# Post-norm transformer stack: the feed-forward stage as a stream of its own, three sequences in flight

## The chip, the cores and the metric

One core of one Trainium2 chip. The metric is device time in microseconds of one launch that handles all eight sequences. The kernel uses the five engines of the core: PE (TensorE, matmuls and transposes into PSUM), DVE (VectorE), ACT (ScalarE), POOL (GpSimd) and SP (SyncE), which issues all DMAs.

## The reference

Eight sequences of 512 tokens, width 128, go through four blocks, each followed by a layer norm of input plus block. All inputs are f32.

```
x = LN(x + attention0(x))    # 16 heads of 8, distance bias per head
x = LN(x + ffn(x))           # fp4 quantise-dequantise of x, then 352 gate/up: silu(gate)*up, fp4 again, down
x = LN(x + attention1(x))    # 16 heads of 8, no bias
x = LN(x + local(x))         # two layers: 8 heads of 64, window 64, rotary; then a gelu layer of 341
```

The sequences are independent of one another. Within a sequence each block needs all of the one before.

## The kernel before

A sequence is four tiles of 128 tokens. The work is cut into named steps, such as `(0, "s1", g, t, pr)` (first scores of attention 0) or `("l", 1, "wo", 0)`. Four lists of steps exist: the **front** (`front_steps`, L67: attention 0, the feed-forward stage `f`, attention 1, in this order), and the three parts of the **back**, the local block: `head_steps` (projections and rotation), `local_steps` (scores, values) and `foot_steps` (output projection and gelu layer), for layers 0 and 1.

**Order of the work.** A string of digits, written out by hand (`BOTH_ORDER`, L57), says from which list each next step is taken: 0 is the front, 1 to 3 the back. Each engine walks the same merged list in order and does its share of each step (`run_steps`, L159). So each engine's queue is fixed, and an instruction that waits holds up all that stands behind it on its engine. `program` (L363) runs three segments:

```
            run_steps(FIRST, front(FIRST, 0, 0), weights())
            with eng.Fori(0, seqs - 1) as r:
                run_steps(BOTH, front(BOTH, r, r + 1), *(part(BOTH, r, r) for part in (heads, local, foot)))
            run_steps(LAST, *(part(LAST, 0, seqs - 1) for part in (heads, local, foot)))
```

FIRST is the front of sequence 0 alone, with the weight preparation. Each of seven turns of BOTH merges the front of sequence r+1 with the back of sequence r. LAST is the back of sequence 7 alone. So two sequences are in flight.

**In a turn**, the digits put attention 0 beside local layer 0 (steps 0 to 130), then the feed-forward stage beside the end of layer 0 and the first projections of layer 1, then attention 1 beside the rest of layer 1 (from step 156).

**PSUM** is a ring of four slots of 128x1024 f32. Each step that fills PSUM takes the slot after the last (`Segment`, L127), and PE waits until the reader of the fill four before has freed it. DVE reads first scores (L915, the maxima) and local scores (L1003), ACT takes the exponentials and most copies (all at L573).

**The feed-forward stage** is a chain: DVE normalises and rounds x to fp4 (`fp4_norm` L770, `fp4_round` L759), POOL multiplies the scale back (`fp4_scale`, L481, L485), PE transposes, then L1247 makes gate and up for each tile, ACT the silu, DVE the product (L944), then DVE and POOL quantise in two halves, PE transposes (`hT`), and L1261 projects down. Its scratch (`h4`, `a4`, `s4`, `c4`, `hqT`) lies in `fbig`, which the attentions use for `qkT`, `qmT` and the probabilities. `close_block` (L865) adds the residual into `y`, takes the moments, waits for POOL's inverse root (`rsqrt`, L470), and writes `x`.

**The attention's start** is a chain too: transposed x (ACT), projection (L1181), bias (L885, DVE), split into three bf16 parts (L898 to L910 on DVE, `part0` on ACT), then 64 transposes of `aug` (L1079) on PE. The maxima's parts are cleared by POOL at `(a, "proj")`.

**The back** keeps rotated keys and queries transposed in `lqkT`, three tiles deep. DVE sums squares (L978) and rotates (L980, L989, L992), POOL takes inverse roots (L529) and the sine part (L533). L1374 is the gelu layer's last projection (`w2`), which waits for DVE's last `w1` product (L1039, `hid_ready` at L1041). `xb` is a copy of the block's input (L972). The result goes to `res`, from which SP stores it; SP loads `x_next` once attention 0 has closed.

Of the kernel before, what the change touches and what calls it, by code (L numbers as in the profile page):

```python
# [56 lines left out]
BOTH_ORDER = ("0010100010000110100012010001000010201000002100000000000210002002010200000021000202000300200202000200"  # L57
              "0000020020000300000030000330330030300000001100101000011100010201011000002000000210001020210001000200"
              "000000020002000200002000020000000200302002000020020000000303300000003000033003003033")
LAST_ORDER = ("1111111211121212122121222223222233333333111111111121212122221122222322223333333333")  # L60
# [6 lines left out]
def front_steps():  # L67

    steps = []
    for a in range(2):  # L70
        steps += [((a, "xT"), 2, True)] + [((a, "qkv", i), 3, True) for i in range(2)]
        steps += [((a, "aug", i), 4, False) for i in range(3)]
        steps += [((a, "qkT", g), 2, True) for g in range(QUADS)]
        steps += [((a, kind) + i, 1.2, True) for kind, i in attention_order()]
        steps += [((a, "aT"), 2, True), ((a, "proj"), 4, True), ((a, "norm"), 2, False)]
        if a == 0:
            steps += [(("f", "q1", i), 2, False) for i in range(2)] + [(("f", "xqT"), 2, True)]

            steps += [(("f", "gu", t), 0 if t else 8, True) for t in range(T)]
            steps += [(("f", "q2", i, half), 2.5, False) for half in range(2) for i in range(2)]  # L80
            steps += [(("f", "hT", c), 2, True) for c in range(3)] + [(("f", "down"), 4, True), (("f", "norm"), 2, False)]
    return steps
# [35 lines left out]
def interleaved(streams, digits):  # L118

    left, order = [iter(s) for s in streams], []  # L120
    for d in digits:
        order.append(next(left[int(d)]))
    assert len(order) == sum(len(s) for s in streams)
    return [(step, fills) for step, _, fills in order]
# [67 lines left out]
def build(nc, ins, out, seqs=SEQS):  # L192
    ctx = ExitStack()
    with ctx:
# [8 lines left out]
        FRONT, BACK = front_steps(), [head_steps(), local_steps(), foot_steps()]  # L203


        WEIGHTS = weight_steps()
        FIRST = Segment(interleaved([FRONT, WEIGHTS], "0" * 26 + "1000010000001" + "0" * 12 + "1001" + "0" * (len(FRONT) - 50)), [1] + [0] * (RING - 1) + [1])
        BOTH = Segment(interleaved([FRONT] + BACK, BOTH_ORDER), FIRST.after(1))
        LAST = Segment(interleaved([[]] + BACK, LAST_ORDER), BOTH.after(seqs - 1))

        assert BOTH.order.index(("l", 0, "xT")) < BOTH.order.index((0, "proj"))

# [39 lines left out]
        part0 = sb("part0", [P, T, 2, D], BF16)  # L252
# [9 lines left out]
        oT = sb("oT", [P, 2, 2, 2 * P])  # L262
# [18 lines left out]
        res = sb("res", [P, T, D])  # L281
        xTb = sb("xTb", [P, S])
        bbig = sb("bbig", [P, 9 * 1024])
# [3 lines left out]
        lqkT = bbig[:, 6144:9216].rearrange("p (c s) -> p c s", c=8)  # L287
# [38 lines left out]
        x_ready = sem("x_ready")  # L326
# [5 lines left out]
        var_ready = [sem("var_front"), sem("var_back")]  # L332
        rstd_ready = [sem("rstd_front"), sem("rstd_back")]
# [29 lines left out]
        def program(eng, weights, front, heads, local, foot):  # L363

            run_steps(FIRST, front(FIRST, 0, 0), weights())
            with eng.Fori(0, seqs - 1) as r:
                run_steps(BOTH, front(BOTH, r, r + 1), *(part(BOTH, r, r) for part in (heads, local, foot)))
            run_steps(LAST, *(part(LAST, 0, seqs - 1) for part in (heads, local, foot)))


        @block.sync
        def _(sp):
# [12 lines left out]
            load_a(y[:, 0:3, :], ins["wqkv0"].rearrange("(c p) d -> p c d", p=P))  # L385
            load_a(yb[:, 0:3, :], ins["wqkv1"].rearrange("(c p) d -> p c d", p=P))
            load_a(y[:, 3, :], ins["wo0"])
# [6 lines left out]
            load_a(part0[:].rearrange("p t s c -> p (t s c)"), ins["alibi_b"])  # L394
# [1085 lines left out]
```

## Time and profile before

| | |
|---|---|
| median of 3 runs | 2639.59 us (2635.3 to 2642.89) |
| profiled execution, own time | 2650.73 us |
| its span | 2648.9 us |
| mean granted clock of TensorE | 0.854 |
| PE busy | 1890.7 us, 71% |
| DVE busy | 1631.3 us, 62% |
| ACT busy | 1391.8 us, 53% |
| POOL busy | 719.0 us, 27% |

The span runs from the first to the last instruction; 1.8 us of the execution's own time lie around it. Busy shares are means over segments that differ. In a timeline, the bracket gives the engine's idle time before the instruction and what ended it. The granted clock is a share of TensorE's full speed, averaged over the stretch.

### The profile page before, as it was taken

To read this page: it belongs to the slowest core of one execution; us is meant where nothing else is said; L and a number is where in the kernel's file an instruction comes from. 1 tells how busy PE (TensorE), PEld (TensorE's weight loads), DVE (VectorE), ACT (ScalarE), POOL (GpSimd) and SP (SyncE) were. 2 spreads that over 40 slices of the span, in tenths; PEclk is the share of its full clock that TensorE was granted. 3 is DMA by queue.
4 is the path that set the end of the run, shared out by engine and by line. 5 is a ranking of instruction groups with operands and counts; after the bars stand their busy time and mean duration, and the time that the engine had idled before them with its cause. 6 is when DMAs were issued, how large, how long until landed. Compare 5 with 4: busy or idle time off the path is not lost.

```text
span 2648.9 us, 50345 instructions
## 1 busy us (share of the span) xinstructions
PE 1890.7 (71%) x19185; PEld 1180.4 (45%) x19185; DVE 1631.3 (62%) x2763; ACT 1391.8 (53%) x1958; POOL 719.0 (27%) x836
## 2 busy tenths in 40 slices
PE   4647596787868687695967868686776959677655
PEld 2332354444545354453544445453544536444424
DVE  6445656857577664857568575776657575685333
ACT  3425463665547554474636656475645746265323
POOL 1100413314141331514133141422315141331332
PEclk8867798898979988798978989799897989789778
DMA  3000000000000000000000000000000000000000
GB/s 112 5 0 1 1 2 5 1 6 1 5 1 2 6 2 5 1 2 5 2 5 1 6 1 5 1 2 6 2 5 1 2 5 2 0 1 5 1 1 5
DMA packets 20876, 14.76 MB, mean 6 GB/s; under 512 B 6819, under 2 KB 19469, under 8 KB 20621
## 3 DMA queue, kind: packets, MB, share of 16 engines
q1 hardware_dynamic: 20621, 11.32, 1.5%
q8 instruction: 165, 2.70, 0.4%
q14 instruction: 90, 0.74, 0.1%
HBM read 9.21 MB, written 2.10 MB: 4 GB/s over the span
## 4 chain that ended last, share of the span: by engine, by line
PE 46%; issue 16%; DVE 15%; ACT 9%; POOL 5%; DVEq 5%; POOLq 2%; ACTq 2%; DMA 0%; SPq 0%
PE ring L1079 12%; PE ring L1161 7%; ACT fbig L573 4%; PE ring L1146 3%; DVE neg_max L915 3%; PE ring L1135 3%; PE ring L1293 2%; PE ring L1290 2%; PE ring L1331 2%; PE ring L1347 2%; ACT lprob L573 2%; POOL lrn L529 2%; DVE lneg L1003 2%; POOL bbig L533 2%; PE ring L1247 2%
## 5 line engine op out<-in xcount | busy, mean ns | idle before, releaser
L573 ACT ACTIVATE fbig<-ring 128x1024 f32<-128x1024 f32 (+5 forms) x696 | 714.9, 1064 | 369.4 <-PE ring L1079 260.2
L915 DVE TENSOR_REDUCE neg_max<-ring 128x2 f32<-128x1024 f32 x512 | 606.6, 1218 | 223.5 <-PE ring L1125 122.4
L529 POOL TENSOR_TENSOR lrn<-lss,neg_half 128x16 f32<-128x16 f32 x64 | 214.5, 3352 | 364.1 <-DVE lss L983 363.7
L573 ACT ACTIVATE bbig<-ring 128x1024 f32<-128x1024 f32 x192 | 189.5, 1030 | 194.3 <-PE ring L1079 119.2
L1135 PE MATMUL ring<-fbig 51*128 51x512 bf16 (+1 forms) x1024 | 214.1, 433 | 101.1 <-ACT lprob L573 75.3
L1161 PE MATMUL ring<-fbig,v_all 128*32 128x256 f32 x4096 | 264.3, 401 | 17.2 <-ACT fbig L573 13.6
L1146 PE MATMUL ring<-fbig 51*128 51x512 bf16 (+1 forms) x1024 | 203.3, 411 | 53.3 <-ACT lprob L573 35.8
L1079 PE MATMUL ring<-identb,aug 128*128 128x128 bf16 x1536 | 132.9, 260 | 132.6 <-issue 72.8
L533 POOL TENSOR_TENSOR bbig<-bbig,rot_s 128x256 f32<-128x256 f32 x256 | 227.2, 916 | 0.0
L573 ACT ACTIVATE lprob<-ring,lneg 128x128 f32<-128x128 f32 x512 | 138.9, 383 | 108.5 <-DVE lneg L1003 107.3
L1079 PE MATMUL ring<-ident,bbig 128*128 128x128 f32 x585 | 108.6, 343 | 121.3 <-DVE bbig L992 99.1
L473 POOL TENSOR_TENSOR rstd<-mv,neg_half 128x4 f32<-128x4 f32 x48 | 54.6, 1138 | 510.9 <-DVE mv L797 510.9
L1079 PEld LDWEIGHTS ring<-identb,aug 128*128 128x128 bf16 x1536 | 119.6, 120 | 157.8 <-issue 139.9
L495 POOL TENSOR_TENSOR aug<-neg_max,zeros 128x16 bf16<-128x16 f32 x64 | 17.0, 266 | 619.0 <-DVE neg_max L915 357.5
L1161 PEld LDWEIGHTS ring<-fbig,v_all 128*32 128x32 f32 x4096 | 126.1, 114 | 123.9 <-issue 38.9
L1290 PE MATMUL ring<-wl_qkv,xTb 128*128 128x512 f32 x256 | 135.4, 662 | 28.6 <-ACTq L685 15.0
L1125 PE MATMUL ring<-alibi_d,identb 64*128 64x128 bf16 x1024 | 153.1, 230 | 0.0
L1125 PE MATMUL ring<-alibi_d,shift_id 64*128 64x128 bf16 x1024 | 148.9, 230 | 0.0
L1079 PEld LDWEIGHTS ring<-ident,bbig 128*128 128x128 f32 x585 | 88.3, 179 | 136.0 <-issue 81.8
L978 DVE TENSOR_REDUCE lss<-bbig 128x16 f32<-128x1024 f32 x64 | 77.9, 1217 | 107.3 <-ACTq L697 103.3
L1125 PEld LDWEIGHTS ring<-alibi_d,shift_id 64*128 64x128 bf16 x1024 | 104.9, 102 | 73.5 <-issue 23.3
L1135 PEld LDWEIGHTS ring<-fbig 51*128 51x128 bf16 (+1 forms) x1024 | 51.7, 99 | 169.0 <-ACT lprob L573 82.7
(159 smaller groups left out, 3500.6 us busy)
## 6 DMA issues: line engine op xcount, KB each, us to landing
x_next<-in_x SPq DMA_DIRECT2D x8, 256.0 KB, 2.8
out<-res SPq DMA_DIRECT2D x8, 256.0 KB, 3.1
wl_qkv<-in_wl_qkv SPq DMA_DIRECT2D x1, 1536.0 KB
w<-in_w SPq DMA_DIRECT2D x1, 682.0 KB
rot_c<-in_rot_c SPq DMA_DIRECT2D x2, 256.0 KB
rot_s<-in_rot_s SPq DMA_DIRECT2D x2, 256.0 KB
wl_o<-in_wl_o SPq DMA_DIRECT2D x2, 256.0 KB
part<-in_alibi_b SPq DMA_DIRECT2D x1, 256.0 KB, 5.2
```

Source lines behind the costliest of these rows:

```text
L473: G.tensor_tensor(rstd[side][:], mv[side][:, :, 1], neg_half[:, 0:T], ALU.pow).then_inc(rstd_ready[side], 1)
L529: G.tensor_tensor(lrn[:, t, :], lss[:, t, :], neg_half[:, 0:16], ALU.pow).then_inc(lrn_ready, 1)
L533: G.tensor_tensor(lsq[:, t % 2, side, :, 32 * half:32 * half + 32], lqk[:, t % 2, side, :, 32 - 32 * half:64 - 32 * half], rot_s[:, l, t, ...
L573: return nc.scalar.activation(dst, src, func, **k)
L915: release(V.tensor_reduce(neg_max[:, g, t, 2 * pr:2 * pr + 2], take(a, "s1", *i)[:].rearrange("p (m s) -> p m s", m=2), op=ALU.max, axis=A ...
L978: V.tensor_reduce(lss[:, t, :], lsq[:, t % 2].rearrange("p s h d -> p (s h) d"), op=ALU.add, axis=AX)
L1079: return nc.tensor.transpose(dst, src, idt[0:k, 0:k])
L1125: last = mm(o[:, m * S + t * P:m * S + (t + 1) * P], (identb, shift_id)[half][rows, :], alibi_d[rows, half, 2 * g + m, :], start=False, st ...
L1135: last = mm(o[:, m * S:(m + 1) * S], qkT[rows, g, pr, 0, t * P:(t + 1) * P], qkT[rows, g, pr, 1, :], start=True, stop=a == 1)
L1146: last = mm(o[:, m * S:(m + 1) * S], qkT[rows, g, pr, 1, t * P:(t + 1) * P], qmT[rows, g % 2, pr, :], start=True, stop=a == 1)
L1161: last = mm(o[row:row + 32, 0:2 * P].rearrange("p (b q) -> p b q", b=2), v_all[:, v0:v0 + 32], queries, start=t == 0, stop=t == T - 1)
L1290: last = mm(o[:, 512 * s:512 * s + 512], xTb[:, t * P:(t + 1) * P], wl_qkv[:, l, 512 * s:512 * s + 512], start=True, stop=True)
```

## The change

The feed-forward stage becomes a fifth list. A turn now works on three sequences: attention 0 and the feed-forward stage of sequence r+2, attention 1 of sequence r+1, the back of sequence r. Digit 0 takes from both attentions, 1 from the feed-forward stage, 2 to 4 from the back. Steps that a segment lacks are skipped.

```diff
+FIRST_ORDER = ("0000000000000000000000000050000500000050000000000005005000000000000000000000000000000000000000000011"
+         "11111111111111")
+ORDER = ("0002000220000000200020020000220320203200302000000000200000033300020003000000002000300030003000000300"
+         "0300400330003000300404000440440011400401200121200000002002000120001102032002010020003200103000200301"
+         "200030300200000030000002003100030103300034303000300300041400004001000410040040404404")
...
+        FIRST = Segment(interleaved([ATT[0], FFN, [], [], [], WEIGHTS], FIRST_ORDER), [1] + [0] * (RING - 1) + [1])
+        SECOND = Segment(interleaved([ATT[0] + ATT[1], FFN] + NO_BACK, ORDER), FIRST.after(1))
+        BOTH = Segment(interleaved([ATT[0] + ATT[1], FFN] + BACK, ORDER), SECOND.after(1))
+        NEXT = Segment(interleaved([absent(ATT[0]) + ATT[1], absent(FFN)] + BACK, ORDER), BOTH.after(seqs - 2))
+        LAST = Segment(interleaved([[], []] + BACK, LAST_ORDER), NEXT.after(1))
...
+            run_steps(FIRST, attentions(FIRST, 0, (0, 0, 0)), ffn(FIRST, 0, 0), weights())
+            run_steps(SECOND, attentions(SECOND, 0, (0, 1, 1), (1, 0, 2)), ffn(SECOND, 0, 1))
+            with eng.Fori(0, seqs - 2) as r:
+                run_steps(BOTH, attentions(BOTH, r, (0, r + 2, r * 2 + 3), (1, r + 1, r * 2 + 4)), ffn(BOTH, r, r + 2), *back(BOTH, r, r))
+            run_steps(NEXT, attentions(NEXT, 0, (1, seqs - 1, 2 * seqs - 1)), *back(NEXT, 0, seqs - 2))
+            run_steps(LAST, *back(LAST, 0, seqs - 1))
```

Buffers: the feed-forward stage gets its own `fbuf` and two-buffer rounding in place of three. `y` and `res` go, sums and norms are made in place in `x_next`, `x` and `yb`. `part0` moves into `fbig`, `oT` becomes single, `lqkT` two tiles deep.

```diff
-        h4 = fbig[:, 0:n4]
-        a4 = fbig[:, n4:2 * n4]
-        s4 = fbig[:, 2 * n4:3 * n4]
-        c4 = fbig[:, 3 * n4:4 * n4]
...
+        fbuf = sb("fbuf", [P, n4 + 3 * S])
+        h4 = fbuf[:, 0:n4]
+        x_mid = fbuf[:, 0:T * D].rearrange("p (t d) -> p t d", t=T)
+        hqT = fbuf[:, n4:n4 + 3 * S].rearrange("p (c s) -> p c s", c=3)
+        step_x = fbuf[:, n4:n4 + n4 // 2]
+        xqT = fbuf[:, n4:n4 + S]
...
-                        if t == 3:
-                            act.wait_ge(filled, seg.filled((*L, "sc", 1), turn))
-                        release(copy(lqkT[:, :, t % 3 * P:t % 3 * P + P], take(*L, "rT", t)[:].rearrange("p (c q) -> p c q", c=8)),
+                        if t >= 2:
+                            act.wait_ge(filled, seg.filled((*L, "sc", t - 1), turn))
+                        release(copy(lqkT[:, :, t % 2 * P:t % 2 * P + P], take(*L, "rT", t)[:].rearrange("p (c q) -> p c q", c=8)),
```

On DVE, attention 1 starts with a copy out of `x_mid`, and the feed-forward stage closes into it. SP loads the next `x_next` after that close and stores from `yb`:

```diff
+                io = (x_next, x)[a]
+                yield (a, "xT")
+                if a == 1:
+                    if seg is not SECOND:
+                        dve.wait_ge(filled, seg.filled(("l", 0, "xT"), turn))
+                    V.tensor_copy(x[:], x_mid)
+                    dve.drain().then_inc(x_attn_ready, 1)
...
+                release(V.tensor_tensor(x_next[:], take("f", "down")[:, 0:S].rearrange("p (t d) -> p t d", t=T), x_next[:], ALU.add), "f", "down")
+                dve.drain()
+                moments(2, x_next)
+                yield ("f", "norm")
+                normalise(2, x_mid, x_next, n + 1)
+                dve.drain().then_inc(x_mid_ready, 1)
...
+                    if l == i == 0:
+                        dve.wait_ge(out_done, 16 * n + 16)
...
+                sp.wait_ge(x_mid_ready, i + 3)
+                sp.dma_start(x_next[:], rows(bass.ds(i + 3, 1))).then_inc(x_in, 16)
                 sp.wait_ge(out_ready, i + 1)
-                sp.dma_start(out[bass.ds(i, 1)].rearrange("o (t p) d -> p (o t) d", p=P), res[:]).then_inc(out_done, 16)
+                sp.dma_start(out[bass.ds(i, 1)].rearrange("o (t p) d -> p (o t) d", p=P), yb[:]).then_inc(out_done, 16)
```

In PE's queue `(1, "xT")` waits for `x_attn_ready`, and the first `qkT` of an attention also for `clear_ready`, which POOL sets when the maxima's parts are cleared.

The new order of a turn around the feed-forward stage, a star marking steps that fill no PSUM (numbers are places in the list):

```
126: l.0.hT 0.proj l.0.w1.0 l.0.w1.1 0.norm* 1.xT f.q1.0* f.q1.1* l.0.w1.2 1.qkv.0 1.qkv.1 l.0.w2 1.aug.0* f.xqT
140: l.1.xT 1.aug.1* 1.aug.2* f.gu.0 l.1.qk.0 f.gu.1 l.1.qk.1 1.qkT.0 1.qkT.1 1.qkT.2 1.qkT.3 1.s1.0.0.0
161: f.gu.2    166: f.gu.3    167, 177, 188, 199: f.q2*    227, 233, 256: f.hT    265: f.down    270: f.norm*
280: l.1.w2 end.0* 1.norm* end.1*
```

## Rows read from the trace of the kernel before

**Rows 1.** The page, its span and part 1: busy us and share per engine.

```profile
span 2648.9 us, 50345 instructions
...
PE 1890.7 (71%) x19185; PEld 1180.4 (45%) x19185; DVE 1631.3 (62%) x2763; ACT 1391.8 (53%) x1958; POOL 719.0 (27%) x836
```

**Rows 2.** The tile `res`: the DMAs that store a finished sequence.

```profile
L435 SPq DMA_DIRECT2D out<-res x6: 390/391/423, 584.3 to 2127.1; - x6
...
L438 SPq DMA_DIRECT2D out<-res x2: 377/383/389, 2437.6 to 2646.4; - x2
```

**Rows 3.** Windows by stage, us from the span's start; the first line names the columns.

```profile
core 0: us, PE busy (x) PEld busy (x) DVE busy (x) ACT busy (x) POOL busy (x), PEclk, DMA share, GB/s
14.00:128.00 114.00, 71.16 (x785) 40.66 (x785) 61.32 (x96) 51.65 (x62) 8.19 (x21) 0.80 0.14 42
128.00:173.00 45.00, 16.84 (x56) 12.61 (x56) 20.85 (x46) 5.52 (x9) 4.84 (x4) 0.61 0.02 6
173.00:276.00 103.00, 71.67 (x530) 33.68 (x531) 50.19 (x76) 52.00 (x57) 6.12 (x20) 0.70 0.00 1
584.00:723.00 139.00, 105.80 (x1262) 65.53 (x1260) 87.10 (x140) 82.28 (x115) 41.08 (x49) 0.90 0.01 3
723.00:771.00 48.00, 27.41 (x108) 20.24 (x108) 31.57 (x58) 12.93 (x20) 18.73 (x14) 0.75 0.02 6
771.00:893.00 122.00, 97.38 (x1034) 58.85 (x1034) 83.69 (x145) 80.00 (x114) 29.95 (x40) 0.93 0.01 3
2434.00:2527.00 93.00, 51.29 (x485) 35.96 (x485) 36.13 (x76) 33.06 (x60) 33.22 (x30) 0.76 0.01 4
2527.00:2540.00 13.00, 10.33 (x40) 5.62 (x38) 2.94 (x4) 2.17 (x4) 0.00 (x0) 0.85 0.00 1
2540.00:2649.00 109.00, 57.55 (x518) 39.54 (x518) 39.42 (x80) 35.18 (x63) 33.64 (x30) 0.79 0.01 3
```

**Rows 4.** Windows of six turns, their sum and mean.

```profile
sum 1853.00, PE 1380.43 PEld 865.16 DVE 1213.50 ACT 1038.25 POOL 538.58; mean PE 230.07 PEld 144.19 DVE 202.25 ACT 173.04 POOL 89.76
```

**Rows 5.** Timeline of PE, one turn: start, us, [idle before <-releaser].

```profile
599.24 5.20 PE L1079 MATMUL ring<-identb,aug 128*128 128x128 bf16 x64 [9.01 <-issue]
...
726.84 5.40 PE L1374 MATMUL ring<-w,bbig 128*128 128x128 f32 x24 [4.52 <-DVEq L1041]
...
757.67 2.82 PE L1079 MATMUL ring<-ident,fbig 128*128 128x128 f32 x12 [13.59 <-POOL fbig L485]
...
773.98 2.85 PE L1181 MATMUL ring<-wqkvT,xT 128*128 128x384 f32 x8 [2.04 <-ACT xT L573]
...
780.96 1.09 PE L1079 MATMUL ring<-ident,bbig 128*128 128x128 f32 x8 [2.63 <-DVE bbig L992]
...
788.14 6.28 PE L1079 MATMUL ring<-identb,aug 128*128 128x128 bf16 x64 [4.37 <-DVEq L910]
```

**Rows 6.** Timeline of PE, end of the last turn.

```profile
2427.21 2.84 PE L1374 MATMUL ring<-w,bbig 128*128 128x128 f32 x24
```

**Rows 7.** Timeline of DVE, rounding of the two halves of the hidden layer.

```profile
743.08 0.53 DVE L764 TENSOR_SCALAR fbig<-fbig 128x704 f32<-128x704 f32 x1
...
743.68 0.89 DVE L766 TENSOR_TENSOR fbig<-fbig 128x704 f32<-128x704 f32 x1
...
751.87 0.88 DVE L764 TENSOR_SCALAR fbig<-fbig 128x704 f32<-128x704 f32 x1
...
752.82 1.25 DVE L766 TENSOR_TENSOR fbig<-fbig 128x704 f32<-128x704 f32 x1
```

**Rows 8.** The groups of lines L529 and L533 on POOL: ns min/median/max.

```profile
L529 POOL TENSOR_TENSOR lrn<-lss,neg_half x64: 2898/3286/3841, 285.3 to 2581.1; 128x16 f32<-128x16 f32 x64
...
L533 POOL TENSOR_TENSOR bbig<-bbig,rot_s x256: 710/726/1711, 289.1 to 2586.4; 128x256 f32<-128x256 f32 x128
```

**Rows 9.** The group of line L972 on DVE, and the page's DMA issue of `x_next`.

```profile
L972 DVE COPY xb<-x x8: 417/418/427, 276.8 to 2437.8; 128x512 f32<-128x512 f32 x8
...
x_next<-in_x SPq DMA_DIRECT2D x8, 256.0 KB, 2.8
```

More of the change, by code:

```diff
@@ L64, with attention_steps @@
                ("v", 1), ("ro", 3), ("rT", 3)]
[L67 to L82, printed above, removed]
+def attention_steps(a):
+    steps = [((a, "xT"), 2, True)] + [((a, "qkv", i), 3, True) for i in range(2)]
+    steps += [((a, "aug", i), 4, False) for i in range(3)]
+    steps += [((a, "qkT", g), 2, True) for g in range(QUADS)]
+    steps += [((a, kind) + i, 1.2, True) for kind, i in attention_order()]
+    return steps + [((a, "aT"), 2, True), ((a, "proj"), 4, True), ((a, "norm"), 2, False)]
@@ L123, in interleaved, with absent @@
     assert len(order) == sum(len(s) for s in streams)
-    return [(step, fills) for step, _, fills in order]
+    return [(step[0], step[2]) for step in order if step is not None]
+def absent(steps):
+    return [None] * len(steps)
 class Segment:
@@ L361, in build, with program, attentions, back @@
         HALF = [(0, n4 // 2), (n4 // 2, n4)]
[L363 to L368, printed above, removed]
+        def program(eng, weights, attend, ffn, heads, local, foot):
+            def attentions(seg, turn, *which):
+                for a, n, k in which:
+                    yield from attend(seg, turn, a, n, k)
+            def back(seg, turn, n):
+                return [part(seg, turn, n) for part in (heads, local, foot)]
+            run_steps(FIRST, attentions(FIRST, 0, (0, 0, 0)), ffn(FIRST, 0, 0), weights())
[4 more added lines that the diff above has]
+            run_steps(LAST, *back(LAST, 0, seqs - 1))
         @block.sync
@@ L1234, in front @@
-                yield from attention(0)
+                yield (a, "xT")
+                o = claim(a, "xT")
+                src = (x_next, x)[a]
+                if a == 0:
+                    pe.wait_ge(x_in, n * 16 + 16)
+                else:
+                    pe.wait_ge(x_attn_ready, n + 1)
+                for t in range(T):
+                    last = transpose(o[:, t * P:(t + 1) * P], src[:, t, :])
+                fill(last)
+                for i in range(2):
+                    yield (a, "qkv", i)
+                    o = claim(a, "qkv", i, after=[(a, "xT")])
+                    for b in range(2):
+                        t = 2 * i + b
+                        last = mm(o[:, 512 * b:512 * b + 3 * D], xT[:, t * P:(t + 1) * P], wqkvT[:, a, :], start=True, stop=True)
+                    fill(last)
```

521 lines of the change are left out of this document (242 added, 279 removed).

## The prediction, made before the changed kernel was built or run

> **What bounds the kernel now.** I read four views, from coarse to fine. The page's first part says that no engine is full: PE, the busiest, works 71% of 2648.9 us [rows 1]. So the end is set by waits in the fixed order, and I look for where PE stands still. The stores of finished sequences give the segments. Six leave one turn apart from 584.3 to 2127.1, so a turn takes (2127.1 - 584.3) / 5 = 308.6 us; FIRST ends at about 275.7, and LAST takes from 2437.6 to the end, 211.3 [rows 2]. The windows by stage split this [rows 3]. In FIRST, alone on the chip: attention 0 with the weights 114, feed-forward stage 45, attention 1 103. In a turn: attention 0 beside layer 0 takes 139 (stage A), with PE busy 105.8, 76%; the feed-forward stage 48, with PE busy 27.4, 57%; attention 1 beside the rest of layer 1 122, PE 97.4, 80%. The last two are stage B, 170 us. In LAST a local layer alone takes 93 + 13 and 109. Over six turns PE is busy 230.1 of 308.6 us, DVE 202.3, ACT 173.0 [rows 4].
>
> The timeline of PE shows what the middle stage lacks [rows 5]. PE waits 4.52 us for `hid_ready`, since DVE has the next quantisation in its queue ahead of the last product, then 13.59 us for POOL's scaling at the end of the fp4 chain. Right after it the chain that starts attention 1 costs 2.04 + 2.63 + 4.37 = 9.0 us. A chain of one sequence, with too little beside it: this is what the change goes for.
>
> **The change, part by part.** The work per sequence stays: the in-place sums, the fp4 rounding in two buffers and the norms are the same instructions on the same shapes. I cost them at nothing, since they take the same DVE time. Added is one DVE copy of 128x512 per sequence, 0.42 us by the like copy [rows 9].
>
> *Stage B.* Start from 48 + 122 = 170.
> 1. The idle time of the feed-forward stage is 48 - 27.4 = 20.6 [rows 3]. Attention 1 of another sequence now fills it, apart from the 4.5 for `hid_ready`, whose cause stays (DVE's quantisation still stands ahead of the last product). So -16.1.
> 2. While attention 1 splits its projections, PE now has `w2`, `xqT`, layer 1's `xT`, two `gu` and two `qk` to do. The 9.0 of idle time go: -9.0.
> 3. A new wait: `(1, "xT")` stands in PE's queue ahead of the last `w1` and needs DVE's norm and copy. Queued behind it are `w1`, both `qkv` and `w2`, and on ACT the gelu. The price lies between the copy's 0.42 and the 4.52 that PE waits there now; the norm is late by more than the copy, so +3.
> 4. The fp4 work of DVE comes in bursts of five or four instructions between the maxima. Each burst takes some 3 us, and PE can run ahead by four slots only. Alone, the stage costs DVE 20.9 us [rows 3]. If the ring covers all bursts it adds 0, if none, 20.9. DVE would be at (83.7 + 31.6) / 155 = 74%, neither free nor full, so I take the middle, +10.4.
> 5. POOL's work now meets more of DVE's. The same rounding took 0.53 + 0.89 without POOL's rotation beside it and 0.88 + 1.25 with it, 0.7 more for two instructions [rows 7]. There are 15 of these per turn, so between 0 and 5 us; half of them meet POOL already, and others gain by the move: +0.5.
> 6. The clock. The same 24 matmuls of `w2` took 5.40 us in the feed-forward stage, after PE had stood still, and 2.84 at the end of the last turn [rows 5, 6]; the mean granted clock there was 0.75 against 0.93 in attention 1 [rows 3], which is a mix of the two levels of 1.2 and 2.4 GHz. `w2` and the down projection, 24 matmuls each, can gain up to 2 x 2.6; I take -4.
>
> The sum is 170 - 16.1 - 9.0 + 3 + 10.4 + 0.5 - 4 = 154.8, say **155**. Its bounds are 145 (bursts hidden) and 169 (none hidden, and POOL's 5).
>
> *Stage A* keeps its parts. In its start, PE waits 9.01 us for `aug` [rows 5], and the new order puts DVE's split ahead of layer 0's first sums; I take 1 off: 138, between 135 and 142. Keys two tiles deep make `rT` 2 and 3 wait for `sc` 1 and 2. In the new order these stand ahead on PE, which works in order, so the wait is over when ACT comes to it: 0. Nor does the single `oT` wait, for the same reason. `clear_ready` is set before the norm that the next attention needs: 0.
>
> *SP's queue.* The load of `x_next` moves from after attention 0 to after the feed-forward close, 14 places before the turn ends. It lands in 2.8 us [rows 9], a turn's 284 places take 1.09 us each, so about 15 us cover it: 0 in the turns, about 3 once, between FIRST and SECOND, where nothing covers it. Behind it the store waits for `out_ready`, which comes later anyway. DVE's wait for `out_done` at the first `wo` comes a third of a turn after the store: 0.
>
> *The ends of the pipeline* now cost more, as three sequences have to fill and drain.
> - FIRST: 128 + 45 = 173 [rows 3].
> - SECOND, attention 0 of sequence 1, then attention 1 of sequence 0 beside a feed-forward stage, no back: 3 for the load; attention 0 took 114 with weight work that cost DVE 61.3 - 50.2 = 11 us, so 105; attention 1 alone took 103, and the fp4 bursts beside it add half of 20.9: 113. Together 221.
> - NEXT, back of sequence 6 beside attention 1 of sequence 7: the local layer alone up to its gelu layer, 93 [rows 3], then stage B without the feed-forward stage. That is 155 without the bursts (10.9) and without its matmuls, 16.8 alone at a granted clock of 0.61 and so nearer 11 here: 133. Together 226.
> - LAST: 211.3, the same steps.
>
> The sum is 173 + 221 + 226 + 211.3 + 6 x (138 + 155) = 831.3 + 1758 = 2589.3, against 2648.9. In other words, the ends and the turn that is dropped took 275.7 + 211.3 + 308.6 = 795.6 and take 831.3 now, 36 more, and six turns give back 15.6 each. The profiled execution's own time was 2650.7 and the median 2639.6, a factor of 0.9958: (2589.3 + 1.8) x 0.9958 = **2580**.
>
> **Rivals.** What a measurement of this kernel can tell from no change is about 0.3%, 8 us.
> - *More than forecast*: the ring and the other streams cover the bursts. For it: DVE is idle for a quarter of B even then. B = 148, turn 286, and the time 831.3 + 1716 = 2547, as a median 2538. Chance 0.2.
> - *Slower*: DVE's bursts stop the ring. Place: between `f.gu.2` and `f.q2` of the second half, where maxima, local sums and quantisation share DVE and PE has only 51-row scores of 0.4 us to run ahead with. Price: all of 20.9 and POOL's part, B = 169, turn 307, in all 831.3 + 1842 = 2673.3, as a median 2664. It decides from B = (2648.9 - 831.3) / 6 - 138 = 165 on. Against it: DVE had a burst of the same length in its queue in stage A (`qk` sums and rotations), where PE kept 76%. Chance 0.15.
> - *The port*: POOL's instructions hold DVE's up. [Rows 7] show 0.35 each. If each of the 15 met a whole rotation of POOL, 0.73 [rows 8], and DVE passed it on, B would be 155 + 11 = 166, the time 2655.3 and the median 2646, no change. Chance 0.08.
> - *It doesn't fill the gap*: waits in the new places (items 3 and 4) differ from what I read out of the list; between 2600 and 2640. Chance 0.05.
>
> Of the port the Trainium skill (SBUF — State Buffer, Who interferes with whom) says that a DVE instruction with two SBUF inputs and a GpSimd one that reads SBUF exclude each other, and the later one waits until the first is done. By that rule alone the wait could be as long as the 3.3 us of POOL's inverse root. The trace agrees that the two slow each other, but with 0.35 us, not with a whole instruction [rows 7, 8]. The sum above goes by the rows.
>
> **How the numbers follow.** My forecast has 0.52, own range 2555 to 2610. With the others, faster by over 0.3% has 0.52 + 0.2 + 0.05 = 0.77, within 0.3% 0.08, slower by over 0.3% 0.15. For 8 in 10, the range reaches to B = 146 with A = 137 below (2520) and to B = 167 above (2650).
>
> **What would show it.** After the change, stores leave 293 us apart. The gap of 13.59 us before `hT`'s transposes is gone, and no gap above 3 us stands before `aug`'s transposes in stage B. PE's busy share in a turn rises from 75% to 78 or 79%, the granted clock from 0.87 to about 0.90. The first store comes at 173 + 221 + 293 = 687, the last two 211 apart. Wrong would be: turns over 303 us, or maxima (L915) in stage B that start late because DVE was at fp4 work, with PE waiting for a slot behind them.

## The result, and the profile after

The changed kernel takes 2530.69 us, median of 4 runs (2525.76 to 2535.22), beside 2641.24 (2635.3 to 2646.11) for the kernel before: a ratio of 0.9582, 95% interval 0.9555 to 0.9609. The forecast was 2580, so the gain is 110 us instead of 60. That is below the forecast's own range (2555 to 2610) and inside the wide one (2520 to 2650), near its lower edge. The profiled execution has a span of 2524.0 us.

First the page of the changed kernel, its span and part 1, in the same columns as [rows 1].

```profile
span 2524.0 us, 49969 instructions
...
PE 1853.8 (73%) x19185; PEld 1133.2 (45%) x19185; DVE 1595.8 (63%) x2771; ACT 1388.5 (55%) x1959; POOL 681.1 (27%) x836
```

The counts of PE and POOL are those of before, and DVE has the eight copies more. Yet all are busy for less time: PE by 37 us, DVE by 35, POOL by 38. The stores come next, the tile `yb` of the changed kernel (ns min/median/max, first to last time), as [rows 2] did it for `res`.

```profile
L455 SPq DMA_DIRECT2D out<-yb x5: 390/390/418, 653.2 to 1786.3; - x5
L458 SPq DMA_DIRECT2D out<-yb x3: 372/378/389, 2069.5 to 2520.9; - x3
```

A turn takes (1786.3 - 653.2) / 4 = 283.3 us (forecast 293, before 308.6). The first store comes at 653.2 (forecast 687). The windows by stage of the changed kernel answer to [rows 3]: FIRST in two parts, SECOND in two, the two stages of the second turn, the whole third turn, NEXT, LAST.

```profile
core 0: us, PE busy (x) PEld busy (x) DVE busy (x) ACT busy (x) POOL busy (x), PEclk, DMA share, GB/s
14.00:126.00 112.00, 68.14 (x785) 39.71 (x785) 61.54 (x97) 52.12 (x65) 8.19 (x21) 0.82 0.15 45
126.00:171.00 45.00, 16.92 (x56) 12.61 (x56) 20.73 (x45) 5.52 (x9) 4.83 (x4) 0.61 0.00 0
171.00:269.00 98.00, 62.64 (x776) 36.83 (x776) 50.20 (x75) 50.52 (x55) 6.14 (x20) 0.83 0.01 4
269.00:375.00 106.00, 75.15 (x588) 37.94 (x588) 69.83 (x119) 57.72 (x66) 11.17 (x24) 0.81 0.01 3
...
652.00:787.00 135.00, 106.65 (x1263) 66.27 (x1261) 86.35 (x144) 81.15 (x114) 38.11 (x49) 0.89 0.01 4
787.00:936.00 149.00, 118.92 (x1135) 72.01 (x1136) 111.77 (x202) 91.18 (x129) 46.12 (x54) 0.93 0.01 3
936.00:1219.00 283.00, 224.01 (x2396) 137.58 (x2395) 197.03 (x341) 172.34 (x243) 84.23 (x103) 0.91 0.01 3
...
2070.00:2313.00 243.00, 167.18 (x1566) 101.98 (x1567) 126.78 (x223) 119.19 (x182) 73.19 (x79) 0.82 0.01 3
2313.00:2524.00 211.00, 118.56 (x1039) 79.54 (x1037) 75.55 (x146) 68.98 (x123) 65.86 (x59) 0.78 0.01 2
```

Stage A is 135 (138 forecast), stage B 149 (155). The ends take 171 + 204 + 243 + 211 = 829 against 831 forecast, but in other parts: SECOND was 17 shorter, NEXT 17 longer. The first turn behind SECOND takes 278 instead of 283.3; counted with six full turns, as the forecast did it, the ends have 2524.0 - 6 x 283.3 = 824.

The kernel before has two kinds of turns in its profile, and [rows 3] show one of the shorter kind. From a store to DVE's first fp4 instruction on x, three of its six turns take 139.0 to 139.3 us and three take 143.0 or 143.1; this is stage A of one of the latter:

```profile
891.40:1034.50 143.10, 108.25 (x1256) 65.76 (x1254) 87.19 (x139) 81.00 (x112) 41.08 (x49) 0.87 0.01 3
```

The mean of the six is 141.1. Cut by the same two marks, all turns of the changed kernel have 134.2 or 134.3. By means of turns the change took 6.8 us off stage A and 18.8 off stage B.

The timeline of PE at the start of stage B of the changed kernel answers to [rows 5].

```profile
787.43 0.78 PE L1085 MATMUL ring<-ident,x 128*128 128x128 f32 x4 [3.28 <-DVEq L868]
...
793.89 2.84 PE L1377 MATMUL ring<-w,bbig 128*128 128x128 f32 x24
...
805.03 1.95 PE L1085 MATMUL ring<-identb,aug 128*128 128x128 bf16 x32
807.61 1.96 PE L1085 MATMUL ring<-identb,aug 128*128 128x128 bf16 x32 [0.62 <-DVE fbuf L945]
...
816.97 1.97 PE L1085 MATMUL ring<-ident,bbig 128*128 128x128 f32 x8 [1.77 <-DVE bbig L998]
...
837.96 1.97 PE L1085 MATMUL ring<-ident,bbig 128*128 128x128 f32 x8 [6.44 <-DVE bbig L998]
...
846.25 0.39 PE L1147 MATMUL ring<-fbig 51*128 51x512 bf16 x2 [1.93 <-DVE neg_max L904]
...
882.26 0.66 PE L1085 MATMUL ring<-ident,fbuf 128*128 128x128 f32 x4
```

Three gaps are gone: the 4.52 before `w2`, the 13.59 before `hT` (its first transposes are the last line, with no wait), and nearly all of the 9.0 of the attention's start chain. `w2` (24 matmuls) now runs in 2.84 us, at the granted clock's upper level. One gap is new and foreseen, 3.28 for the copy at `(1, "xT")`. One has grown and was not foreseen: 6.44 before the transposes of a rotated tile (`rT` 1), which wait for L998; the longest wait of this kind in stage B of the kernel before was 3.0.

### The profile page after: what moved, and what is told of

The parts are those of the page before. It is cut to its first block, busy times and chain, and to the rows that moved or that the text cites. A ratio compares the mean times of both kernels' runs of the same rounds, so it can differ in the third digit from the quotient of the medians.

```text
span 2524.0 us, 49969 instructions
## 1 busy us (share of the span) xinstructions
PE 1853.8 (73%) x19185; PEld 1133.2 (45%) x19185; DVE 1595.8 (63%) x2771; ACT 1388.5 (55%) x1959; POOL 681.1 (27%) x836
## 4 chain that ended last, share of the span: by engine, by line
PE 49%; DVE 22%; issue 9%; ACT 9%; DVEq 7%; ACTq 2%; POOL 1%; POOLq 1%; DMA 0%; SPq 0%
PE ring L1085 11%; PE ring L1162 7%; DVE neg_max L904 6%; PE ring L1370 4%; ACT fbig L591 4%; PE ring L1293 3%; PE ring L1147 3%; DVEq L996 3%; PE ring L1334 3%; PE ring L1296 3%; PE ring L1350 3%; PE ring L1136 3%; DVE lneg L1009 2%; DVE bbig L998 2%; PE ring L1251 2%
## 5 line engine op out<-in xcount | busy, mean ns | idle before, releaser
L591 ACT ACTIVATE fbig<-ring 128x1024 f32<-128x1024 f32 (+2 forms) x640 | 684.4, 1114 | 170.7 <-PE ring L1085 81.7
L904 DVE TENSOR_REDUCE neg_max<-ring 128x2 f32<-128x1024 f32 x512 | 606.4, 1218 | 200.0 <-PE ring L1126 119.2
L547 POOL TENSOR_TENSOR lrn<-lss,neg_half 128x16 f32<-128x16 f32 x64 | 196.2, 3066 | 454.7 <-DVE lss L989 450.0
L1136 PE MATMUL ring<-fbig 59*128 59x512 bf16 (+1 forms) x1024 | 210.5, 428 | 89.9 <-ACT fbig L591 54.6
L1085 PE MATMUL ring<-ident,bbig 128*128 128x128 f32 x585 | 121.5, 372 | 201.3 <-DVE bbig L998 173.3
L1162 PE MATMUL ring<-fbig,v_all 128*32 128x256 f32 x4096 | 253.6, 389 | 9.4 <-ACT fbig L591 7.4
L1147 PE MATMUL ring<-fbig 59*128 59x512 bf16 (+1 forms) x1024 | 195.3, 399 | 63.1 <-DVE neg_max L904 28.7
L591 ACT ACTIVATE lprob<-ring,lneg 128x128 f32<-128x128 f32 x512 | 139.0, 383 | 162.9 <-DVE lneg L1009 162.8
L551 POOL TENSOR_TENSOR bbig<-bbig,rot_s 128x256 f32<-128x256 f32 x256 | 199.9, 811 | 0.0
L1293 PE MATMUL ring<-wl_qkv,xTb 128*128 128x512 f32 x256 | 148.1, 715 | 15.7 <-ACTq L694 15.7
L1085 PE MATMUL ring<-identb,aug 128*128 128x128 bf16 x1536 | 115.1, 237 | 55.4 <-DVEq L899 20.2
L1085 PEld LDWEIGHTS ring<-identb,aug 128*128 128x128 bf16 x1536 | 101.4, 107 | 81.3 <-issue 66.1
L1136 PEld LDWEIGHTS ring<-fbig 59*128 59x128 bf16 (+1 forms) x1024 | 51.5, 99 | 159.9 <-ACT fbig L591 70.5
```

The lines of the kernel that those rows point to most:

```text
L547: G.tensor_tensor(lrn[:, t, :], lss[:, t, :], neg_half[:, 0:16], ALU.pow).then_inc(lrn_ready, 1)
L551: G.tensor_tensor(lsq[:, t % 2, side, :, 32 * half:32 * half + 32], lqk[:, t % 2, side, :, 32 - 32 * half:64 - 32 * half], rot_s[:, l, t, ...
L591: return nc.scalar.activation(dst, src, func, **k)
L904: release(V.tensor_reduce(neg_max[:, g, t, 2 * pr:2 * pr + 2], take(a, "s1", *i)[:].rearrange("p (m s) -> p m s", m=2), op=ALU.max, axis=A ...
L1085: return nc.tensor.transpose(dst, src, idt[0:k, 0:k])
L1136: last = mm(o[:, m * S:(m + 1) * S], qkT[rows, g, pr, 0, t * P:(t + 1) * P], qkT[rows, g, pr, 1, :], start=True, stop=a == 1)
```

## The experiments

All ratios are to the kernel before. A turn is worked out from the stores of finished sequences. Experiments on the changed kernel keep its buffers, those on the kernel before keep that one's; only the order or the named piece of work differs.

**Order and overlap.** The first kernel is the changed one with the old order, attention 1's steps again behind the feed-forward stage.

```diff
-... w1.1 0.norm 1.xT q1.0 q1.1 w1.2 1.qkv.0 1.qkv.1 w2 ... (new order, 284 places)
+... w1.1 0.norm 1.xT q1.0 w1.2 q1.1 w2 xqT gu.0-3 q2 ... hT down norm ... 1.qkv.0 ... (old order)
```

> The changed kernel with the old order of steps: three sequences in flight and all new buffers, but the feed-forward stage again stands as a block ahead of attention 1's projections. Theory (the gain is the overlap of the feed-forward chain with attention 1): the turns go back to about 305 us, the gap of some 13 us before the transposes of the hidden layer is back, and since the pipeline's ends are longer the kernel is slower than the one before: 171 + 246 + 6 x 305 + 243 + 211 = 2701, ratio to before 1.02. Rival (buffers, in-place sums or less meeting of DVE and POOL bring the gain): turns stay near 283, ratio 0.96.

Measured: 2724.78 us, ratio 1.0331 (1.0308 to 1.0355). The turn is (1950.0 - 721.1) / 4 = 307.2. Its windows by stage:

```profile
721.00:862.00 141.00, 105.35 (x1256) 65.83 (x1254) 87.37 (x140) 80.91 (x112) 41.07 (x49) 0.87 0.01 3
862.00:909.00 47.00, 27.55 (x116) 19.17 (x117) 31.39 (x57) 14.10 (x20) 18.74 (x14) 0.78 0.00 0
909.00:1028.00 119.00, 94.47 (x1025) 56.51 (x1024) 83.53 (x146) 77.18 (x110) 29.54 (x40) 0.93 0.02 4
```

PE's longest wait in the 47 us stage stands before `hT` (total us, times, longest):

```profile
PE ring L1085 <- POOL fbuf L529: 14.3, 2, 13.6
```

The 47 us stage with PE busy for 27.5 is back, and its hole too. Three sequences and new buffers alone give next to nothing in a turn (307.2 for 308.6), and filling and draining costs more. Next, the kernel before with attention 0's stage in the new order, and the changed kernel with that stage in the old order.

```diff
 before, stage A:  0.xT 0.qkv.0 l.0.xT 0.qkv.1 l.0.qk.0 0.aug.0-2 l.0.qk.1 0.qkT.0-3 l.0.ro.0 l.0.rT.0 0.s1 ...
 new, stage A:     0.xT 0.qkv.0 0.qkv.1 l.0.xT 0.aug.0-2 l.0.qk.0 l.0.qk.1 0.qkT.0-3 0.s1 x3 l.0.ro.0 0.s1 x3 l.0.rT.0 ...
```

> The kernel before, two sequences, with the new order in stage A alone. Theory (the order of stage A is a gain of its own that needs no third sequence): 5 to 7 us less in each of 7 turns, 2639 - 42 = 2597, ratio 0.984. Rival (it is worth something only with three sequences): ratio 1.00.

> The changed kernel with the old order in stage A (attention 0 beside layer 0) and the new one from attention 1's first step on. Theory (two gains that add: stage A 140.7 in the old order against 134 in the new, stage B 166.5 against 149): stage A takes 140 to 141 again and stage B stays at 149, a turn 290, the whole 2524 + 6 x 6.5 = 2563, ratio to before 0.973. Rival (stage A is shorter only because of what stage B leaves behind): nothing changes, ratio 0.958.

Measured: 2588.3 us, 0.9807 (0.9789 to 0.9826), turn 300.4, for the kernel before with the new stage A; 2595.46, 0.9829 (0.9811 to 0.9848), turn 292.5, for the changed one with the old. So the order of stage A, with no third sequence, is worth 51 us, and the rest 44 alone; together they gave 110. In the turn, the new order took stage A from 141.1 (mean of six turns) to 133.2 in the one, and the old order took it from 134.3 to 142.7 (140 to 144) in the other: some 8 us either way. The second run missed both of its expectations (290 and 0.973, or no change). The run with the old order throughout differs from it by stage B's order alone, and the two lie 2724.78 - 2595.46 = 129 us apart: this is what the feed-forward stage's new place is worth once three sequences are in flight. That order also moved some of layer 1's steps among attention 1's, and no run separates these. The waits of PE in stage A say where its 8 us come from; first the kernel before (893 to 1032 us, a longer turn), then the changed one (936 to 1070); columns are total us, times, longest.

```profile
PE ring L1135 <- ACT lprob L573: 7.7, 2, 5.7
PE ring L1079 <- issue: 7.3, 1, 7.3
PE ring L1146 <- ACT lprob L573: 5.1, 2, 4.5
```

```profile
PE ring L1085 <- DVE bbig L998: 6.8, 2, 5.2
PE ring L1085 <- DVEq L899: 4.3, 1, 4.3
PE ring L1136 <- ACT lprob L591: 3.9, 1, 3.9
```

Scores of attention 0 stood 12.8 us for ring slots behind local scores, whose exponentials ACT makes head by head (`lprob`); now 3.9. The wait for `aug` fell from 7.3 (9.01 in the turn of [rows 5]) to 4.3. The wait for rotations, 1.1 before, took 5.7 of that back.

**Can two sequences fill the hole?** Two orders of the kernel before: `w2` moved into the quantisation and layer 1's rotation, transposes and values ahead of `hT`, then `w2` moved alone.

```diff
-w2 xqT gu.0-3 q2.0.0 q2.1.0 l.1.xT l.1.qk.0 q2.0.1 q2.1.1 l.1.qk.1 hT.0 l.1.ro.0 hT.1 hT.2
+xqT gu.0-3 q2.0.0 w2 q2.1.0 l.1.xT l.1.qk.0 q2.0.1 l.1.qk.1 q2.1.1 l.1.ro.0 l.1.rT.0 l.1.v.0 hT.0 hT.1 hT.2
+xqT gu.0-3 q2.0.0 w2 q2.1.0 l.1.xT l.1.qk.0 q2.0.1 q2.1.1 l.1.qk.1 hT.0 l.1.ro.0 hT.1 hT.2
```

> The kernel before, two sequences, with another order around the feed-forward stage: w2 moved into the quantisation of the hidden layer, with rotation, transposes and values of layer 1 ahead of the hidden layer's transposes, so that the two gaps of 4.5 and 13.6 us have other work in them. Theory (the gap is a chain on DVE, which is 95% busy in it, so order alone can't remove it): 0 to 3 us less per turn, ratio 0.99 to 1.00. Rival (any better order would do, the third sequence isn't needed): 10 us less per turn, ratio 0.973.

> The kernel before, with one step moved: the gelu layer's w2 behind the first q2 step, so that it fills PE while DVE quantises. A fair repeat of the question whether an order can fill the hole of the feed-forward stage with two sequences only, since the run that moved nine steps lengthened the chain. Order alone: PE's wait of 4.5 us for w2 goes and the hole before hT shrinks by w2's 2.7 to 5 us, turn 304 to 306 us (before 308.8), ratio 0.985 to 0.993. Third sequence needed: the chain of the feed-forward stage is DVE's and POOL's and does not get shorter when PE's work moves inside it, but w2 no longer stands ahead of it; turn 307 to 310, ratio 0.995 to 1.005.

Measured: 2730.36, 1.034 (1.0318 to 1.0362), turn 320.5; and 2691.64, 1.0171 (1.0133 to 1.0208), turn 316.3. All four expectations missed: both are slower. The first moves the same `w2` and then rotations ahead of `hT` as well. The timeline of PE in the kernel before, and then that of the second:

```profile
733.36 5.00 PE L1247 MATMUL ring<-wguT,xT 128*128 128x352 f32 x16 [0.69 <-ACT xT L573]
...
740.38 3.70 PE L1290 MATMUL ring<-wl_qkv,xTb 128*128 128x512 f32 x8 [1.58 <-ACTq L685]
```

```profile
1053.83 1.12 PE L1079 MATMUL ring<-ident,fbig 128*128 128x128 f32 x4 [8.12 <-POOL fbig L485]
1055.63 7.73 PE L1247 MATMUL ring<-wguT,xT 128*128 128x352 f32 x16 [0.69 <-ACT xT L573]
1063.20 2.84 PE L1374 MATMUL ring<-w,bbig 128*128 128x128 f32 x24
1068.73 1.11 PE L1079 MATMUL ring<-ident,yb 128*128 128x128 f32 x4 [2.69 <-DVE yb L1043]
1071.37 5.41 PE L1290 MATMUL ring<-wl_qkv,xTb 128*128 128x512 f32 x8 [1.53 <-ACTq L685]
1089.06 2.82 PE L1079 MATMUL ring<-ident,fbig 128*128 128x128 f32 x12 [12.29 <-POOL fbig L485]
```

and of DVE, between the halves of the quantisation:

```profile
1077.10 1.22 DVE L978 TENSOR_REDUCE lss<-bbig 128x16 f32<-128x1024 f32 x1 [5.46 <-ACTq L697]
```

`w2` had filled the wait for the first quantisation. Without it PE stands 8.12 us, and `gu`, which begins at the lower clock (granted 0.50 over its first 3.4 us), takes 7.73 us where it took 5.00. `w2` itself gains, 2.84 for 5.40. Two more waits follow, 2.69 for `w2`'s sum `yb` and 1.53, and `qk` takes 5.41 where it took 3.70. Behind `w2`, layer 1's `xT` and `qk` come later too, and DVE, in its own queue, waits 5.46 us for `qk`'s copy before it may quantise the second half. From the norm of attention 0 to `hT` it is 43.6 us instead of 35.4. `w2` belongs to the other sequence and needs nothing of this chain; it stood in one wait of the chain, and moving it to the next uncovered the first and, through the fixed queues, delayed the rest. Two orders were tried, and both lose; that no order of two sequences can fill the hole isn't shown. What the third sequence adds is an attention 1 that does not need this feed-forward stage's result, and with it much more work to put beside the chain.

**The fp4 bursts.** The changed kernel with DVE's fp4 arithmetic in the feed-forward stage left out (it leaves out the quantisation of x and of the hidden layer, keeping a copy and POOL's scaling by 1), and with the same arithmetic three times over.

```diff
-                fp4_norm(h4[:, 0:T * D], x_next[:].rearrange("p t d -> p (t d)"), 0, T * D // FB)
+                light_norm(h4[:, 0:T * D], x_next[:].rearrange("p t d -> p (t d)"))    # a copy
...
-                fp4_round(h4[:, 0:T * D], step_x[:, 0:T * D])
+                light_round()                                                           # sets the semaphore
```

> The changed kernel without DVE's fp4 arithmetic of the feed-forward stage (maxima of the blocks, scales, rounding left out, one copy stays; 15.8 us of DVE per sequence). My forecast had half of these bursts on the path: then a turn falls by 8 us and the whole by 48 + 14 (first segment, where the chain stands alone) + 6 = 68, to a span of 2456, ratio to before 0.932. Rival (the bursts are hidden, as segment NEXT suggests, whose stage B without a feed-forward stage takes 146 against 148.5): a turn falls by about 2, the whole by 14 + 12 = 26, span 2498, ratio 0.948.

> The changed kernel with the first parts of the fp4 arithmetic on DVE done three times over (maxima, scales, inverses, masks; same values), 15.6 us of DVE more per sequence; the longest burst grows from about 3 to 6.5 us. Theory (a fixed share of the bursts is on the path, the 3.4 of 15.8 us that leaving them out gave back): 4 us more per turn, the whole 2524 + 17 + 24 + 3 = 2568, ratio to before 0.975. Rival (the ring hides bursts up to some 3 us and nothing beyond): 10 to 12 us more per turn, the whole about 2615, ratio 0.992.

Measured: without, 2489.1, 0.9426 (0.9407 to 0.9445), turn 279.9. DVE is busy for 14.6 us less in a turn (197.3 to 182.7; the expectation had 15.8), which gave 3.4 back. Tripled, 2673.28, 1.0128 (1.0111 to 1.0145), turn 302.9: 15.6 us of DVE work more cost 19.6. The first lies near "hidden"; the second missed both expectations and costs more than its own length. Where the 3.4 lies, the waits of PE in stage B show: the kernel before, the changed one (three lines), and the one without the arithmetic.

```profile
PE ring L1161 <- DVE neg_max L915: 0.2, 1, 0.2
```

```profile
PE ring L1147 <- DVE neg_max L904: 4.1, 4, 1.9
...
PE ring L1334 <- DVE neg_max L904: 1.7, 1, 1.7
...
PE ring L1085 <- DVE neg_max L904: 0.5, 1, 0.5
```

```profile
PE ring L1156 <- DVE neg_max L913: 2.6, 3, 1.9
```

The last kernel also has the 0.5, so PE waits for DVE's maxima 0.2, 6.3 and 3.1 us. So half of the new ones come from the bursts, and they are nearly all that leaving the bursts out gave back. The wait for the rotation (L998) hardly changes, 8.2 to 7.7. The waits of PE in one turn of the tripled kernel:

```profile
PE ring L1087 <- DVE bbig L1000: 19.7, 4, 10.4
...
PE ring L1336 <- DVE neg_max L906: 5.7, 1, 5.7
PE ring L1379 <- DVEq L1051: 5.4, 2, 4.6
```

So the bursts that the kernel has cost under a quarter of their length, and as much again costs more than its length: rotations and maxima wait longer, and `w2` waits 4.6 us and then takes 5.46 instead of 2.84. Where between the two the cover ends isn't shown; there are only these three points.

**Is DVE too full?** From 24 to 88 us into stage B of the changed kernel DVE is busy for 80 to 97% of each 8 us, 90% in all (the expectation read it somewhat too high), and the wait of 6.44 lies there. So the four `q2` steps were moved 20 to 22 places later (and `hT` 0 and 1 a few), then 8 to 14.

```diff
-s1.1.0 ×3 gu.3 q2.0.0 mT.0 ... s1.1.2.0 q2.1.0 ... s2.0.1.1 q2.0.1 ... mT.1 q2.1.1 ... pv.1 hT.0 ... sc.3 s1 hT.1
+late: pv.0.0 q2.0.0 ... mT.1 q2.1.0 ... s2.1.3.0 q2.0.1 ... s2.1.3.1 q2.1.1 ... sc.3 hT.0 ... s2.2.3.0 hT.1
+mid:  l.1.rT.1 q2.0.0 ... pv.0.0 q2.1.0 ... l.1.v.1 q2.0.1 ... oT.0 q2.1.1 ... hT as it was
```

> The changed kernel, with the four steps of the second quantisation (q2) 20 to 25 places later in the order, and the first two transposes hT 4 to 6 places later. In the changed kernel DVE is busy for 7.1 to 7.8 of each 8 us from 24 us to 88 us into stage B, where the q2 steps lie, and only 1.7 to 5.7 of 8 us after that; PE waits there 6.44 us for the local scores' maxima subtraction (L998) and 1.9 for the attention's. Theory (the bursts cost what they cost because they fall in a stretch where DVE is full): moved into the slacker part, stage B shrinks by 2 to 5 us, turn 279 to 281 us, ratio to before 0.948 to 0.955. Rival (DVE's total and the chain through hT, down and norm to the copy at 1.xT decide): turn 283 to 286, ratio 0.958 to 0.965, with the close of the feed-forward stage late.

> The changed kernel, with the four q2 steps 8 to 14 places later and the hT transposes where they are. By the theory of a full stretch of DVE this is half of the way of the run before: turn 281 to 283 us, ratio to before 0.953 to 0.958. By the rival (POOL's scaling of the last half is now late for hT.0, on which PE waits): turn 283 to 287, ratio 0.958 to 0.968, with a wait of PE at the hT transposes.

Measured: late 2579.52, 0.9754 (0.9721 to 0.9786), turn 290.2; mid 2559.79, 0.9683 (0.9651 to 0.9715), turn 285.9. The theory of a full stretch falls. The late kernel is slower than its rival said, too; the middle one has the rival's time, but not the wait at `hT` by which the rival got it. DVE in the changed kernel, 1106 to 1121 us, and in the late one at the same place, 27.0 us on:

```profile
1111.32 0.51 DVE L945 TENSOR_TENSOR fbuf<-fbuf,ring 128x352 f32<-128x352 f32 x1
1111.93 0.89 DVE L781 TENSOR_REDUCE amax<-fbuf 128x44 f32<-128x704 f32 x1
...
1114.97 1.22 DVE L984 TENSOR_REDUCE lss<-bbig 128x16 f32<-128x1024 f32 x1 [0.15 <-issue]
...
1120.01 1.22 DVE L998 TENSOR_TENSOR bbig<-bbig,lrn 128x1024 f32<-128x1024 f32 x1
```

```profile
1138.38 0.51 DVE L945 TENSOR_TENSOR fbuf<-fbuf,ring 128x352 f32<-128x352 f32 x1
1141.51 1.22 DVE L984 TENSOR_REDUCE lss<-bbig 128x16 f32<-128x1024 f32 x1 [2.63 <-ACTq L706]
...
1146.55 1.23 DVE L998 TENSOR_TENSOR bbig<-bbig,lrn 128x1024 f32<-128x1024 f32 x1
```

With the burst of 3 us gone, DVE stands 2.63 us for ACT's copy of the raw keys, and L998 starts 49.35 us after the stage's start instead of 49.84; PE's wait is 5.94 instead of 6.44. This burst had stood in DVE's own idle time. So DVE's busy share was no bound here: the rotation's chain (PE, ACT, DVE sums, L998, PE) was, and its wait stays in the kernel without the arithmetic as well. Moved, the burst stops something that had been on time: in the late kernel PE waits 3.17 us for maxima that it waited 0.52 for (L904, before the transposes of `lprob`), and the granted clock of the 12 us around that wait is 0.60, where the changed kernel has 1.00 in the same steps.

**The copy at `(1, "xT")`,** moved behind the last `w1`:

```diff
-0.norm 1.xT q1.0 q1.1 l.0.w1.2 1.qkv.0
+0.norm l.0.w1.2 1.xT q1.0 q1.1 1.qkv.0
```

> The changed kernel with attention 1's first step (copy out of x_mid, transposes) moved behind the last w1 step, and the first quantisation behind it. Theory (PE's wait of 3.3 us for norm and copy is on the path): it is covered by w1, a turn falls by 2 to 3 us, the whole by 15 to 20, ratio 0.951. Rival (the wait only moves on, to the projections or to w2): nothing, ratio 0.958.

Measured: 2535.45, 0.9599 (0.9577 to 0.9621), turn 283.3, the same as in the changed kernel, as the rival said. PE's waits there are now 2.61 for the copy, 0.78 for its transpose and 2.2 for `xqT`'s copy in place of 3.28 + 0.77.

**NEXT's order.** Attention 1 of the last sequence spread evenly over both local layers, then beside layer 0 in stage A's pattern with layer 1 alone after it. The second also has one more `dve.drain()`, ahead of the copy in NEXT.

```diff
-        NEXT = Segment(interleaved([absent(ATT[0]) + ATT[1], absent(FFN)] + BACK, ORDER), BOTH.after(seqs - 2))
+        NEXT = Segment(interleaved([ATT[1], []] + BACK, NEXT_ORDER), BOTH.after(seqs - 2))
```

> The changed kernel with an order of its own for the segment NEXT: attention 1 of the last sequence is spread over both local layers in place of standing beside the second alone. Theory (each layer alone is a chain of some 105 us with PE half idle, so an attention beside both costs less than one beside the second): NEXT falls from 243 to about 220, the whole to 2501, ratio 0.949. Rival (mixed evenly the two streams wait for each other in the fixed order): NEXT stays at 240 or more, ratio 0.958.

> The changed kernel, but segment NEXT has an order of its own: attention 1 of the last sequence beside local layer 0 in the pattern of a turn's stage A, then layer 1 alone in the order of LAST. In the changed kernel NEXT takes 243 us: layer 0 alone 92, attention 1 with layer 1 about 150. Adding up rows: stage A 135, layer 1 alone about half of LAST's 211, so 105 + some end effects: 236 to 243 us, ratio to before 0.955 to 0.958. Rival (both orders leave the same work with one lone stage, and the run that spread attention 1 evenly gave 275 because its joints were bad; the lone layer 1 also keeps the clock low): 243 to 250 us, ratio 0.958 to 0.961.

Measured: 2561.84, 0.9705 (0.9688 to 0.9721), and 2531.8, 0.9571 (0.9536 to 0.9606). From the turns' last store to the end it is 451.4 us in the changed kernel (2069.5 to 2520.9), 478.7 with the even spread and 451.6 with stage A's pattern. The even spread is slower than its rival said; the other came as the sum of rows had it. Which of the two layers the attention stands beside made no difference here, the pattern did. No version with all the work beat the changed kernel by more than the intervals.

## Why the prediction was right, and where it was off

**Direction and mechanism: right.** The hole of the feed-forward stage was a lever, and an order that spreads this stage beside another sequence's attention 1 takes it away. The run with the old order shows it: same steps, same buffers, hole back, 3.3% slower than before; and with stage B's order alone changed, 129 us come back. The signs came too: PE's share of a turn is 79% (forecast 78 or 79), the granted clock 0.91 (0.90), the last stores lie 211 apart.

**The size, in part luck.** Only stage B was forecast to give much, 15 us in a turn, and it gave 19; stage A was priced at 1 and gave 7. Without stage A's new order the kernel takes 2595.46, a gain of 44. The wide range held the result because it left room for hidden bursts, not because it knew of stage A. The factor from the profiled execution to the median was 0.9958 before and 1.0020 after (2530.69 to 2525.76), so it didn't hold: by spans the forecast was 65 us too high, 2589.3 for 2524.0, and the factor hid 16 of them.

**Stage A (139, forecast 138, measured 135; by means of turns 141.1 and 134.3).** The step that was too small is "I take 1 off". I priced only the wait for `aug`, which alone fell by 3 to 5 us. The new order of the local scores among attention 0's took 8.9 us of waits for ring slots away, which I hadn't listed as a term; longer waits for rotations took 5.7 back. Shown by the pair of runs with stage A swapped: some 8 us a turn in either direction.

**Stage B (170, forecast 155, measured 149),** by its items:
1. The idle time of the stage, -16.1: gone as forecast, and the 4.5 for `hid_ready`, which I said would stay, went too, since the copy and both `qkv` now stand between `w1` and `w2`: -20.6.
2. The start chain, -9.0: shown, 0.62 is left.
3. The wait at `(1, "xT")`, +3: 3.28 measured. Most of it lies ahead of 787, in stage A's window; in exchange the last `w1`, 3.5 us, which ran ahead of this border before, lies behind it, so stage B's sum is about the same. Moved, the wait leaves the time as it is.
4. The bursts, +10.4 as the middle of 0 to 20.9: this was the mis-sized term. 3.4 of 14.6 came back when they were left out, so about 4.9 for the whole 20.9 if the rest behaves like it (an estimate). Near the lower bound, because DVE has idle time of its own where bursts stand; this is shown for one of them, by the late kernel. The middle of a wide range was a choice without a row behind it. The sign that I named for being wrong, maxima that start late with PE waiting behind them, did come in small: 6.3 us of such waits in stage B, half of them by the bursts.
5. DVE and POOL together, +0.5: wrong sign. L992 (now L998) fell from 86.1 to 81.0 us in all, L980 (now L986) from 91.3 to 82.1, POOL busy from 89.8 to 84.2 per turn, DVE from 202.3 to 197.3. So they seem to meet less than before. The order does it: in the changed kernel with the old order the totals are nearly back (POOL 713.7 us of 719.0 before, DVE 1627.6 of 1631.3), and in the kernel before with stage A's new order alone POOL falls from 41.1 to 38.0 us in that stage and DVE from 87.1 to 85.1. By the Trainium skill (SBUF — State Buffer, Who interferes with whom) a DVE instruction with two SBUF inputs contends with a GpSimd one that reads SBUF. No run here isolates one such meeting.
6. The clock, -4: 24 matmuls of `w2` from 5.40 to 2.84, the 24 of the down projection from 5.30 to 2.84, in all -5.0.

With these the sum is 170 - 20.6 - 8.4 + 3.3 + 4.9 - 5.0 = 144.2. Measured are 149. The rest of 5 is terms that I didn't have, by the waits of stage B: PE waits 8.2 us for rotations (L998) where it waited 5.6, 4.2 for ACT's copies of `qkT` before the first scores (L1136) where it waited 0.9, and 3.1 for maxima even without the bursts where it waited 0.2. Together these are 8.8; smaller waits went the other way.

**The ends** came out at 829 for 831 by two errors that cancel, which is luck. SECOND: 204 for 221, as attention 0 without the weight preparation took 98 for 105, attention 1 with the bursts 106 for 113, and the load's 3 was about 0. NEXT: 243 for 226; 92 for the local layer as forecast, but stage B without its feed-forward stage 147 for 133. I had subtracted the bursts' 10.9 and the matmuls' 11 from a stage in which both lie beside other work: the bursts that cost little when added gave little when removed.

**The rivals.** Nearest came "more than forecast": B 148, turn 286, 2538. "Slower" needed B from 165; the kernel with 15.6 us of bursts more shows that state, B 168 and 2673.28 us, near the 2664 worked out for it. "The port" and "it doesn't fill the gap" didn't happen.

**Open.** That POOL and DVE meet less was read from the totals of whole orders, not from single meetings. Where the 15 us between 95 (51 + 44) and 110 come from was not separated: in the changed kernel stage A's order is worth 65 us (2595.46 - 2530.69). Of these, 55 are its 9.2 in each of six turns; NEXT and the beginning are shorter too. Beginnings vary: attention 0 in SECOND took 98 us at a granted clock of 0.83 in the profiled execution of the changed kernel, 102 at 0.80 in the one with the moved copy, with the same code up to there.

## What to carry to other kernels

Before moving a step into a hole, look at what it covers where it stands: in a fixed order `w2` moved to a longer wait uncovered another, and the turn grew by 8 us. Work from a further sequence covers the hole and leaves the other covers where they are. A high busy share over a stretch (here 90%) doesn't make an engine the bound: move one piece and see whether its neighbours move. And when a change rewrites an order by hand, count the waits for ring slots in every stage it touches, not only in the one it is about: here the order of the other stage is worth 51 us of the 110 by itself.

## What was unexpected of the hardware

- A gap of PE costs twice. After 8.12 us of standing still the granted clock was 0.50, the lower of the two levels (1.2 and 2.4 GHz), and `gu` took 7.73 us instead of 5.00, 2.7 us on top of the gap. `w2` took 5.40 us behind a gap of 4.52 and 2.84 where no gap stood before it.
- Spreading DVE's and POOL's work differently, with every instruction kept and one copy more per sequence, took 35 us off DVE's busy time and 38 off POOL's (the profile's spans on POOL are rough): POOL's rotation (L533, now L551) fell from 916 to 811 ns on average, its inverse root (L529, now L547) from 3352 to 3066.
